# One region per expert for all units: 41 full blocks first, 71 blocks in place of 78, and a reordered attention slot

## The chip, the cores and the metric

One core of a Trainium2 chip runs the whole program. The metric is the device time of one launch in microseconds (us), as the median of several runs.

## The reference

Sixteen sequences of 256 query rows (128 wide) attend to 1601 context rows each, then pass a mixture of eight experts, two per row:

```python
x = x + xattn(layernorm(x), ctx, mask)      # Q, K, V projections, masked softmax over 1601 keys
xn = rms_norm(layernorm(x), norm_scale)
scores_topk, idx = top_k(xn @ w_router.T, 2)
weights = softmax(scores_topk)
u, gate = split(moe_linear(xn, idx, w_up))  # each row goes to its two experts, 128 -> 2 x 256
down = moe_linear(u * silu(gate), idx, w_down)   # 256 -> 128
x = x + layernorm(x) + sum(down * weights)
```

## The kernel before

The work has two phases. In the first the 32 **units** (128 query rows each, two per sequence) go through attention, one per **slot**. In the second the rows, sorted by expert, go through the experts in **blocks** of 128 rows.

**A slot on each engine.** Every engine has a list of its own, written out by hand, and works through it in order; semaphores tie them together. In slot u TensorE (PE, `slot`, from L1279) runs: the 12 score products of unit u+1 (L1235); a transpose of `kept` of unit u-2 (L1294); the value product of unit u-1 (L1298); the transposes of unit u's probabilities, in groups `turn(i, k, 0)` to `turn(i, k, 3)` (L1251, 4, 4, 4 and 1 tiles), with the router product (L1277) between the first two; the products with the context, `times_ctx` 0 to 3 (L1269). In even slots it also prepares the next sequence: two transposes (L1212), the query product L1218 and two products with a one-column operand (L1220), which give the query side of the bias.
ScalarE (ACT) runs in its slot: `kept` of unit u-2 (L684); in odd slots the split of the next context (L749); the copy `xnt` of the transpose L1294 (L716); `base_all` (L689); then the copies of the turned groups 0, 1, 2 into SBUF (L723), and the exponentials of unit u+1 (L700). The change doesn't touch ACT's list.
VectorE (DVE) runs the maximum over the scores (L860), the norms, the router's top two, the split of the queries `gt_high`, `gt_low` (L843, L848), with `qbk` between them (L846), and the copy of group 3 (L991).
GpSimd (POOL) counts the choices (L548, L552) and scatters each unit's rows with their two gates to `rows_in` in DRAM, two indirect DMAs per unit (L577).

**The dispatch.** The units fall into two groups of 24 and 8. Each group has its own `rows_in`, with a region per expert; the rows of an expert stand packed in it. So each group ends with up to one partly filled block per expert: 2x24+7 = 55 and 2x8+7 = 23 blocks, 78 in all. For each group DVE works out which expert owns a block and where it starts (`table_blocks`, `table_owners`, `table_starts`): for the first in slots 28, 29 and 30, for the second in block steps 14, 16 and 17. The rest of each last block is overwritten with filler rows by SyncE (SP): `fill_rest` once per group, and `fill_end` for each of the eight experts, at an address that SP must first load from the table (L436).

**A block** m is loaded by SP (`load_block`, L455, into 12 buffers), turned by PE (L1356), split by ACT (L770) and DVE (L1152), multiplied with the expert's weights (L1383), put through the gate by ACT (L780) and DVE (L1174, L1179), turned again (L1400) and multiplied (L1411) two and three steps later; ACT scales the result (L793) and POOL scatters it to `parts` (`send_result`, L638). A load of block m waits for the scatter of block m-12. The last four attention slots (31 to 34, of which only 31 has a full slot) are run inside block steps 0, 2, 5 and 8, and the last unit's rows are scattered at POOL's step 11.

**The end.** SP loads the results of four units at a time (`load_parts`, L469), DVE adds the two choices (L1161) and the base (L1166), SP stores (L474). Three of these eight sums are made inside the block steps from step 65 on, the others behind them; the last two need every block.

## Time and profile before

| | us |
|---|---|
| median of 3 runs | 459.26 (456.94 to 460.4) |
| the profiled execution | 460.92 |
| its span from the first to the last instruction | 459.2 |

| engine | busy us in the span |
|---|---|
| PE, matmul | 397.4 (87%) |
| PE, weight load | 359.9 (78%) |
| DVE | 320.1 (70%) |
| ACT | 286.6 (62%) |
| POOL | 241.4 (53%) |

The profile shows one execution. Its views are: busy time by stage (windows), the instructions in order of time (timeline), the chain of waits that ended last, groups of instructions by line, and DMAs by line. A timeline row gives start, duration, engine, line, operation, output and inputs, how many, and in brackets the idle time before it and what ended it.

### The profile page before, as it was taken

To read this page: it belongs to the slowest core of one execution; us is meant where nothing else is said; L and a number is where in the kernel's file an instruction comes from. 1 tells how busy PE (TensorE), PEld (TensorE's weight loads), DVE (VectorE), ACT (ScalarE), POOL (GpSimd) and SP (SyncE) were. 2 spreads that over 40 slices of the span, in tenths; PEclk is the share of its full clock that TensorE was granted. 3 is DMA by queue.
4 is the path that set the end of the run, shared out by engine and by line. 5 is a ranking of instruction groups with operands and counts; after the bars stand their busy time and mean duration, and the time that the engine had idled before them with its cause. 6 is when DMAs were issued, how large, how long until landed. Compare 5 with 4: busy or idle time off the path is not lost.

```text
span 459.2 us, 10305 instructions
## 1 busy us (share of the span) xinstructions
PE 397.4 (87%) x2742; PEld 359.9 (78%) x2742; DVE 320.1 (70%) x1294; ACT 286.6 (62%) x674; POOL 241.4 (53%) x383
## 2 busy tenths in 40 slices
PE   2479999999999999999999998187989999999960
PEld 2468899899899999999989987175878788888750
DVE  2456787887878888878878788036676676767772
ACT  1145767767667767767676656036666677777650
POOL 1063233556566566565665654116677766566670
PEclk9979999999999999999999999568899999999995
DMA  4942662573573484385276250311233653338716
GB/s 140 316 155 88 211 203 93 207 233 111 198 254 109 175 277 131 128 277 176 90 272 218 75 131 17 93 37 40 61 84 86 160 123 89 83 88 259 213 64 212
DMA packets 60823, 68.59 MB, mean 149 GB/s; under 512 B 6224, under 2 KB 52320, under 8 KB 60768
## 3 DMA queue, kind: packets, MB, share of 16 engines
q1 hardware_dynamic: 56192, 58.45, 40.7%
q0 software_dynamic: 4544, 9.38, 6.1%
q8 instruction: 25, 0.41, 0.4%
q14 instruction: 30, 0.25, 0.2%
q10 hardware_dynamic: 32, 0.10, 0.1%
HBM read 54.35 MB, written 13.57 MB: 148 GB/s over the span
## 4 chain that ended last, share of the span: by engine, by line
PE 67%; DVE 7%; issue 7%; DMA 7%; ACT 6%; POOL 3%; SPq 2%; POOLq 0%; ACTq 0%; DVEq 0%
PE ps L1269 18%; PE ps L1235 13%; PE ps L1383 11%; PE ps L1251 7%; PE ps L1411 6%; PE ps L1400 3%; PE ps L1356 2%; ACT attention L723 2%; DMA ctxt_in<-ctx_cols 2%; POOL parts L638 2%; DMA parts<-mbias,blk_x 2%; PE ps L1218 2%; DVE gt_high L843 2%; PE ps L1212 1%; PE ps L1220 1%
## 5 line engine op out<-in xcount | busy, mean ns | idle before, releaser
L1269 PE MATMUL ps<-attention,ctx_sb 128*128 128x128 f32 (+1 forms) x832 | 115.1, 280 | 7.6 <-ACT attention L723 3.9
L1269 PEld LDWEIGHTS ps<-attention,ctx_sb 128*128 128x128 f32 (+1 forms) x832 | 102.7, 193 | 14.0 <-issue 7.6
L638 POOL DMA_INDIRECT parts<-mbias,blk_x x78 | 78.1, 1001 | 38.8 <-ACT mbias L793 28.9
L577 POOL DMA_INDIRECT rows_in<-kept,place x64 | 81.3, 1270 | 20.3 <-issue 19.2
L723 ACT ACTIVATE attention<-ps 128x512 f32<-128x512 f32 x96 | 56.5, 597 | 38.2 <-PE ps L1251 36.4
L536 POOL TENSOR_TENSOR rstd<-ve,minus_half 128x2 f32<-128x2 f32 x32 | 23.5, 733 | 88.2 <-DVE ve L919 88.2
L1251 PE MATMUL ps<-ident,attention 128*128 128x128 f32 (+1 forms) x416 | 68.7, 281 | 0.0
L860 DVE CUSTOM_DVE_ANT_0 attention<-ps,mbias 128x1608 f32<-128x1608 f32 x32 | 58.6, 1832 | 6.3 <-issue 6.3
L700 ACT ACTIVATE attention<-attention,ebias 128x1601 f32<-128x1601 f32 x32 | 52.0, 1624 | 9.6 <-DVE ebias L878 9.6
L1174 DVE SCALAR_TENSOR_TENSOR mbias<-mbias,ps 128x256 f32<-128x256 f32 x78 | 32.8, 420 | 34.9 <-ACT mbias L780 34.2
L1235 PE MATMUL ps<-ctxt_high,gt_high 128*128 128x402 f32 x128 | 48.4, 378 | 9.2 <-DVE wr_sb L1092 6.2
L1251 PEld LDWEIGHTS ps<-ident,attention 128*128 128x128 f32 (+1 forms) x416 | 51.7, 150 | 0.0
L780 ACT ACTIVATE mbias<-ps 128x256 f32<-128x256 f32 x78 | 30.0, 384 | 32.6 <-PE ps L1383 32.6
L1411 PE MATMUL ps<-wdn_sb,mbias 128*128 x312 | 49.3, 282 | 0.0
L1235 PE MATMUL ps<-ctxt_high,gt_low 128*128 128x402 f32 x128 | 45.4, 354 | 0.0
L1235 PE MATMUL ps<-ctxt_low,gt_high 128*128 128x402 f32 x128 | 45.3, 354 | 0.0
L1411 PEld LDWEIGHTS ps<-wdn_sb,mbias 128*128 128x128 f32 x312 | 42.1, 196 | 0.6 <-issue 0.4
L1383 PE MATMUL ps<-wup_high,xt_high 128*128 x78 | 39.5, 506 | 0.7
L1356 PE MATMUL ps<-ident,blk_x 128*128 128x128 f32 x78 | 22.6, 289 | 14.3 <-DMA blk_x<-rows_in 11.5
L1179 DVE SCALAR_TENSOR_TENSOR mbias<-mbias,ps 128x256 f32<-128x256 f32 x78 | 32.8, 421 | 2.7
L517 POOL TENSOR_TENSOR rstd<-ve,minus_half 128x2 f32<-128x2 f32 x16 | 11.4, 714 | 41.3 <-DVE ve L824 41.3
L1152 DVE TENSOR_TENSOR xt_low<-ps,xt_high 128x128 fp32r<-128x128 f32 x78 | 22.7, 291 | 14.6 <-ACT xt_high L770 14.3
(135 smaller groups left out, 824.0 us busy)
## 6 DMA issues: line engine op xcount, KB each, us to landing
ctxt_in<-ctx_cols SPq DMA_DIRECT2D x16, 800.5 KB, 6.3
mbias<-mbias_dram SPq DMA_DIRECT2D x16, 800.5 KB, 5.5
ctx_sb<-ctx_rows SPq DMA_DIRECT2D x16, 768.0 KB
blk_x<-rows_in SPq DMA_DIRECT2D x78, 65.0 KB, 1.9
attention<-parts SPq DMA_DIRECT2D x8, 512.0 KB, 5.0
x_in<-x SPq DMA_DIRECT2D x16, 128.0 KB, 4.5
wup_in<-w_up_t SPq DMA_DIRECT2D x8, 256.0 KB, 4.9
out<-base_all SPq DMA_DIRECT2D x8, 256.0 KB, 3.0
```

The costliest lines, as they stand in the source:

```text
L577: pool.indirect_dma_start(rows_in[g], bass.IndirectOffsetOnAxis(ap=place[:, c, u:u + 1], axis=0), kept[:, u % KEPT, c], None).then_inc(s_s ...
L638: pool.indirect_dma_start(parts, bass.IndirectOffsetOnAxis(ap=blk_x[:, m % XR, D:D + 1].bitcast(I32), axis=0), blk_y[:, m % YR], None).the ...
L700: act.activation(probs[:, k % 2], scores[:, 0:SK], ACT.Exp, bias=ebias[:, k:k + 1], scale=SCALE, accum_out=esum[:, k:k + 1]).then_inc(s_ex ...
L723: act.activation(probs_t[:, g * BANK:(g + 1) * BANK], ps_turn[:, g % 2], ACT.Copy).then_inc(s_pt_act, 1)
L860: dve.tensor_tensor_reduce(out=scores.rearrange("p (c w) -> p c w", c=SCORE_CHUNKS), in0=ps_scores, in1=mbias[:, j].rearrange("p (c w) -> ...
L1174: dve.scalar_tensor_tensor(sg[:, m % 2], th[:, m % 2], 1.0, ps[:, 2 + m % 2, H:H2], ALU.add, ALU.mult).then_inc(s_sg, 1)
L1179: dve.scalar_tensor_tensor(hid[:, m % 2], sg[:, m % 2], 0.5, ps[:, 2 + m % 2, 0:H], ALU.mult, ALU.mult).then_inc(s_h, 1)
L1235: last = pe.matmul(ps_scores[:, c], queries[:, j, (k % 2) * P:(k % 2 + 1) * P], keys[:, j, c * CW:(c + 1) * CW], start=m == 0, stop=m == l ...
L1251: last = pe.transpose(ps_turn[0:n, g % 2, (t - 4 * g) * P:(t - 4 * g + 1) * P], probs[:, k % 2, t * P:t * P + n], ident[:])
L1269: last = pe.matmul(ps_o[:, 0:P], ctx_sb[0:n, j, t], probs_t[0:n, t * P:(t + 1) * P], start=t == 0, stop=t == KT - 1)
L1383: last = pe.matmul(ps[:, 2 + m % 2], rows[:, m % 2], weights[:, bass.ds(e, 1)].rearrange("p a h -> p (a h)"), start=n == 0, stop=n == len( ...
L1411: last = pe.matmul(ps[:, (1, 6)[m % 2], 0:D], hid_t[:, (m - 3) % 2, c * P:(c + 1) * P], wdn_sb[:, bass.ds(e, 1), c].rearrange("p a d -> p ...
```

## The change

There is one `rows_in` for all 32 units, with one region per expert. After 24 units there are 48 blocks' worth of rows, so that at least 48-7 = 41 blocks are full whatever the router chose; these 41 (`FULL`) are run first. The rest, 30 blocks, are tabled when the last 8 units are in, and these rows fill up the blocks that were partial. 2x32+7 = 71 blocks in all. The first 41 need no filler: the eight `fill_end` move from ahead of block 0 to between the loads of blocks 29 to 36. The first table is made in slots 28 and 29; the second, in steps 14, 16 and 17, sorts 24 segments (three per expert) instead of 8. `load_parts` of the first 24 units starts at load 64 of 71 (before: 67 of 78), and one of the eight sums is made inside the block steps (before: three).

Beside it stand the swaps: the query side of the bias is made by DVE with two multiply-and-sum instructions over 129 columns (`query_bias`) and no longer by PE (L1220); PE's `turn` 0 goes ahead of the `kept` transpose, `turn` 1 ahead of the router product, and `turn` 3 ahead of `times_ctx` 1.

```diff
-    GB = [TOP_K * n + E - 1 for n in GU]
-    NB = sum(GB)
+    FIRST_UNITS = UNITS * 3 // 4
+    NB = TOP_K * UNITS + E - 1
+    FULL = TOP_K * FIRST_UNITS - E + 1
+    COVERED = FULL + 2 * (E - 1) + 1
+    SEGMENTS = 3 * E
-    FILL_LOAD = 28
-    SUM_STEP = GB[0] + 10
-    SUMMED_EARLY = 6
+    FILL_LOAD = FULL - E - 4
+    PART_LOAD = COVERED + 8
+    SUM_STEP = COVERED + 10
+    SUMMED_EARLY = 2
...
             def load_block(m):
-                if m == FIRST_BLOCK[g]:
-                    sp.wait_ge(s_fill[g], 16 * (E + 1))
...
+                if m == 0:
+                    sp.wait_ge(s_owner, 1)
+                    scattered(FIRST_UNITS)
+                if m == FULL:
+                    sp.wait_ge(s_fill, 16 * (E + 1))
+                    scattered(UNITS)
...
-            fill_rest(0)
-            for e in range(E):
-                fill_end(0, e)
+            fill_rest()
             for m in range(NB):
                 load_block(m)
-                if m == FILL_LOAD:
-                    fill_rest(1)
-                if FILL_LOAD < m <= FILL_LOAD + E:
-                    fill_end(1, m - FILL_LOAD - 1)
-                n = m - GB[0] - XR
-                if 0 <= n < GU[0] // CH:
+                if FILL_LOAD <= m < FILL_LOAD + E:
+                    fill_end(m - FILL_LOAD)
+                n = m - PART_LOAD
+                if 0 <= n < FIRST_UNITS // CH:
                     load_parts(CH * n, CH)
...
-                dve.tensor_scalar(qbk[:, j], ps_misc[:, SQ:SQ + QT], side_sb[:, 2:3], None, ALU.add).then_inc(s_qbk, 1)
...
+            def query_bias(i, j):
...
+                take_waits(5)
+                for t in range(QT):
+                    last = dve.tensor_tensor_reduce(out=xn1_wqbk[:, t], in0=xn1[:, j, t], in1=wqbk_rows[:], scale=1.0, scalar=0.0,
+                                                    op0=ALU.mult, op1=ALU.add, accum_out=qbk[:, j, t:t + 1])
+                last.then_inc(s_qbk, 1)
...
                 if is_unit(u) and prep:
                     last_probs_t(i, k)
+                if prep:
+                    query_bias(*nxt)
...
+                if u == FIRST_UNITS + 4:
+                    table_full()
+                if u == FIRST_UNITS + 5:
+                    table_rows(0, FULL, E)
...
             def prep_gt(i, j):
                 pe.wait_ge(s_xtc, b + 1)
-                pe.matmul(ps_misc[:, 0:SQ], wqk_sb[:], xt_sb[:], start=True, stop=True)
-                for t in range(QT):
-                    last = pe.matmul(ps_misc[:, SQ + t:SQ + t + 1], xt_sb[:, t * P:(t + 1) * P], side_sb[:, 1:2],
-                                     start=True, stop=True)
-                last.then_inc(s_gt, 1)
+                pe.matmul(ps_misc[:, 0:SQ], wqk_sb[:], xt_sb[:], start=True, stop=True).then_inc(s_gt, 1)
```

What this does to PE's list in an odd slot, from the last score product on, stands before as

```order
L1235 MATMUL ps<-ctxt_high,gt_low 128x402
L1294 MATMUL ps<-ident,kept 128x128
L1298 MATMUL ps<-wv_sb,o_t 128x128
L1251 MATMUL ps<-ident,attention 128x128 x4
L1277 MATMUL ps<-wr_sb,xnt 128x8
L1251 MATMUL ps<-ident,attention 128x128 x4
L1269 MATMUL ps<-attention,ctx_sb 128x128 x4
```

and in the changed kernel (other line numbers: L1273 scores, L1289 probabilities, L1334 `kept`, L1307 context) as

```order
L1273 MATMUL ps<-ctxt_high,gt_low 128x402
L1289 MATMUL ps<-ident,attention 128x128 x4
L1334 MATMUL ps<-ident,kept 128x128
L1338 MATMUL ps<-wv_sb,o_t 128x128
L1289 MATMUL ps<-ident,attention 128x128 x4
L1315 MATMUL ps<-wr_sb,xnt 128x8
L1307 MATMUL ps<-attention,ctx_sb 128x128 x4
```

Four transposes of probabilities moved from behind the `kept` transpose to ahead of it, and four more ahead of the router product.

On SP's list, the last rows ahead of the first block load stand before as follows (the first two of them are the last of eight such pairs, one per expert)

```order
L437 ISA
L438 DMA rows_in<-filler 128x130
L451 TENSOR_LOAD start_row
L454 ISA
L455 DMA blk_x<-rows_in 128x130
```

and in the changed kernel (L408 and L409 load the last expert's weights, L434 is `fill_rest`) as

```order
L408 DMA wup_in<-w_up_t 128x512
L409 DMA wdn_sb<-w_down_t 128x2x128
L434 DMA rows_in<-filler 128x7x130
L460 TENSOR_LOAD start_row
L463 ISA
L464 DMA blk_x<-rows_in 128x130
```

The eight fills and the load of their addresses are gone from this place.

On DVE, block steps 16 and 17 with the second table stand before as

```order
L1152 TENSOR_TENSOR xt_low<-ps,xt_high 128x128
L1174 SCALAR_TENSOR_TENSOR mbias<-mbias,ps 128x256
L1179 SCALAR_TENSOR_TENSOR mbias<-mbias,ps 128x256
L1134 TENSOR_TENSOR past<-blocks_end,count_f 128x184
L1136 TENSOR_REDUCE owner_f<-past 128x23
L1137 TENSOR_SCALAR owner<-owner_f 128x23
L1152 TENSOR_TENSOR xt_low<-ps,xt_high 128x128
L1174 SCALAR_TENSOR_TENSOR mbias<-mbias,ps 128x256
L1179 SCALAR_TENSOR_TENSOR mbias<-mbias,ps 128x256
L1141 TENSOR_TENSOR past<-past,jump 128x184
L1143 TENSOR_REDUCE start_f<-past 128x23
L1144 SCALAR_TENSOR_TENSOR start_row<-count_f,start_f 128x23
```

and in the changed kernel (without the three rows of block work at the top) as

```order
L1167 TENSOR_TENSOR past<-begins,count_f 128x720
L1169 TENSOR_REDUCE owner_f<-past 128x30
L1171 TENSOR_TENSOR turns<-past 128x30
L1172 SCALAR_TENSOR_TENSOR owner_f<-turns,owner_f 128x30
L1174 TENSOR_SCALAR owner<-owner_f 128x30
L1194 TENSOR_TENSOR xt_low<-ps,xt_high 128x128
L1216 SCALAR_TENSOR_TENSOR mbias<-mbias,ps 128x256
L1221 SCALAR_TENSOR_TENSOR mbias<-mbias,ps 128x256
L1180 TENSOR_TENSOR past<-past,jump 128x720
L1181 TENSOR_REDUCE start_f<-past 128x30
L1182 SCALAR_TENSOR_TENSOR start_row<-count_f,start_f 128x30
```

The four wide instructions go from 184 to 720 columns, and two short ones are new.

## Rows read from the trace of the kernel before

**Rows 1.** Windows by stage: stretch and length, then busy us (count) per engine, PEclk, DMA.
```profile
120.00:280.00 160.00, 154.41 (x1175) 147.34 (x1174) 129.75 (x614) 112.87 (x217) 95.53 (x165) 1.00 0.51 169
285.00:296.00 11.00, 0.35 (x2) 0.18 (x1) 0.92 (x3) 0.48 (x4) 3.65 (x8) 0.67 0.26 73
296.00:306.00 10.00, 8.25 (x36) 7.16 (x36) 3.11 (x19) 3.88 (x9) 0.00 (x0) 0.51 0.32 69
366.00:420.00 54.00, 54.00 (x354) 46.45 (x353) 37.87 (x106) 41.82 (x140) 33.80 (x36) 1.00 0.43 113
452.00:457.00 5.00, 0.00 (x0) 0.00 (x0) 2.77 (x4) 0.00 (x0) 0.00 (x0) 0.50 0.98 343
```
**Rows 2.** Timeline of PE, odd slot 27, behind the scores.
```profile
255.24 0.27 PE L1294 MATMUL ps<-ident,kept 128*128 128x128 f32 x1
...
255.57 0.60 PE L1251 MATMUL ps<-ident,attention 128*128 128x128 f32 x4
256.00 0.29 PE L1277 MATMUL ps<-wr_sb,xnt 128*128 128x8 f32 x2
...
257.01 0.46 PE L1269 MATMUL ps<-attention,ctx_sb 128*128 128x128 f32 x2 [0.23 <-ACT attention L723]
```
**Rows 3.** Timeline of ACT, the same slot.
```profile
255.54 0.28 ACT L716 ACTIVATE xnt<-ps 128x128 f32<-128x128 f32 x1
...
256.26 1.15 ACT L723 ACTIVATE attention<-ps 128x512 f32<-128x512 f32 x2
```
**Rows 4.** Timeline of PE and DVE, even slot 26; last row: slot 28.
```profile
246.32 0.28 PE L1294 MATMUL ps<-ident,kept 128*128 128x128 f32 x1
...
248.22 1.08 PE L1269 MATMUL ps<-attention,ctx_sb 128*128 128x128 f32 x8
...
250.90 0.50 PE L1220 MATMUL ps<-side_sb,xt_sb 128*128 128x1 f32 x4
...
251.44 0.48 DVE L843 TENSOR_SCALAR gt_high<-ps,side_sb 128x256 fp32r<-128x256 f32 x1 [0.19 <-PE ps L1220]
...
252.69 0.49 PE L1269 MATMUL ps<-attention,ctx_sb 65*128 65x128 f32 x2 [0.23 <-DVE attention L991]
...
263.01 0.27 PE L1294 MATMUL ps<-ident,kept 128*128 128x128 f32 x1
```
**Rows 5.** Groups by line, DVE's maximum: count, busy us, mean ns, idle before.
```profile
L860 DVE CUSTOM_DVE_ANT_0 attention<-ps,mbias 128x1608 f32<-128x1608 f32 x32 | 58.6, 1832 | 6.3 <-issue 6.3
```
**Rows 6.** The chain that ended last, from slot 30 to block 0: start, us.
```profile
286.01 0.73 SPq L436
...
290.65 2.75 DMA rows_in<-filler
...
293.91 1.76 DMA blk_x<-rows_in
```
**Rows 7.** Timeline of POOL: the second scatter of unit 23.
```profile
278.43 1.04 POOL L577 DMA_INDIRECT rows_in<-kept,place  x1 [0.16 <-issue]
```
**Rows 8.** DMAs by line: count, median us from issue to landing.
```profile
rows_in<-kept,place POOLq DMA_INDIRECT x64, 3.1
```
**Rows 9.** Timeline of DVE: a wide table instruction at two sizes, and a short one.
```profile
277.45 0.61 DVE L1134 TENSOR_TENSOR past<-blocks_end,count_f 128x440 f32<-128x440 f32 x1
...
339.75 0.17 DVE L1130 TENSOR_SCALAR jump<-blocks 128x8 f32<-128x8 f32 x1
...
342.94 0.34 DVE L1134 TENSOR_TENSOR past<-blocks_end,count_f 128x184 f32<-128x184 f32 x1
```
**Rows 10.** Timeline of PE: first up-product of blocks 20, 30, 66 and 77.
```profile
348.00 0.49 PE L1383 MATMUL ps<-wup_high,xt_high 128*128 x1
...
365.41 0.50 PE L1383 MATMUL ps<-wup_high,xt_high 128*128 x1
...
420.52 0.50 PE L1383 MATMUL ps<-wup_high,xt_high 128*128 x1
...
440.26 0.49 PE L1383 MATMUL ps<-wup_high,xt_high 128*128 x1
```

More of the change, by code:

```diff
@@ new lines, in fill_end, with scattered @@
+            def fill_end(e):
+                if e == 0:
+                    sp.wait_ge(s_owner, 2)
+                    sp.load(end_regs, row_end[0:1])
+                row = sp.snap(end_regs[e], min_val=0, max_val=E * REGION - P)
+                sp.dma_start(rows_in[bass.ds(row, P)], filler[:, e]).then_inc(s_fill, 16)
+            def scattered(units):
+                for r in range(KEPT):
+                    sp.wait_ge(s_scat[r], 16 * TOP_K * len(range(r, units, KEPT)))
+            def load_block(m):
+                k = m % CH
+                if m == 0:
[4 more added lines that the diff above has]
+                    scattered(UNITS)
+                if k == 0 or m == FULL:
+                    n = min(CH - k, (FULL if m < FULL else NB) - m)
+                    sp.load(start_regs[k:k + n], start_row[0:1, m:m + n])
@@ L462, in load_parts @@
+                if u in (0, FIRST_UNITS):
+                    for m in range(done - XR, done):
                         sent(sp, m)
@@ L490, in _ @@
                 store(n)
-            for u in range(GU[0], UNITS, CH):
+            for u in range(FIRST_UNITS, UNITS, CH):
                 load_parts(u, CH)
@@ L1101, in then @@
                 dve.wait_ge(s_plan, planned[0])
-            TABLED = [FIRST_UNIT[g] // 2 + GU[g] // 2 + 2 for g in range(GROUPS_D)]
             def find_places(b):
@@ new lines, in order_segments @@
+            def order_segments(n):
+                then(dve.tensor_tensor_scan(begins[:, 1:n + 1], ones[:, 0:n], segments[:, 0:n], 0.0, ALU.mult, ALU.add))
+                then(dve.tensor_tensor(offsets[:, 0:n + 1], starts[:, 0:n + 1], begins[:, 0:n + 1], ALU.subtract))
+                then(dve.scalar_tensor_tensor(offsets[:, 0:n + 1], offsets[:, 0:n + 1], float(P), regions[:, 0:n + 1], ALU.mult,
+                                              ALU.add))
+                then(dve.tensor_tensor(jump[:, 0:n], offsets[:, 1:n + 1], offsets[:, 0:n], ALU.subtract))
@@ new lines, in table_starts @@
+            def table_starts(first, end, n):
+                js = end - first
+                passed = past[:, 0:js * n].rearrange("p (j s) -> p j s", s=n)
+                then(dve.tensor_tensor(passed, passed, jump[:, 0:n].unsqueeze(1).broadcast_to([P, js, n]), ALU.mult))
+                then(dve.tensor_reduce(start_f[:, 0:js], passed, AX.X, ALU.add))
+                dve.scalar_tensor_tensor(start_row[:, first:end], count_f[:, first:end], float(P), start_f[:, 0:js], ALU.mult,
+                                         ALU.add).then_inc(s_owner, 1)
@@ L1147, in split_block, with table_rows @@
+            def table_rows(first, end, n):
+                table_owners(first, end, n)
+                table_starts(first, end, n)
             def split_block(m):
```

243 lines of the change are left out of this document (115 added, 128 removed).

## The prediction

> **What bounds the kernel now.** I read the windows by stage first [rows 1]. In the attention phase PE shows 154.4 us of matmul in 160, so it looks like the bound; DVE (129.8) and ACT (112.9) have room. Between 285 and 296 PE shows 0.35 us in 11: a hole. From 296 to 306 its granted clock is 0.51 of full, the lower of the two levels (1.2 of 2.4 GHz), after that idle stretch. From 366 to 420 PE is busy throughout: the blocks are PE's, at its full clock.
>
> Then the places where these stretches begin. The chain of waits through the hole [rows 6] goes by SP: it loads the eight row ends at 286.01, issues eight fills one after the other (3.9 us, the last at 290.65), waits 2.75 us for the last to land, and only then fetches block 0 (293.91, 1.76 us). PE takes it up at 295.7: of the 0.35 us in that window nearly all is this, so PE had ended slot 30 by 285.1.
>
> In an odd attention slot the timeline of PE and that of ACT have to be laid side by side [rows 2, 3]. PE ends the `kept` transpose at 255.51 and ACT's copy of it starts at 255.54; in ACT's fixed list the first copy of turned probabilities comes two instructions later (256.26), though these were turned by about 256.0; PE then stands idle for 0.23 us until that copy is there, at 257.01. So from the `kept` transpose to the first context product a chain of 1.77 us (257.01 - 255.24) runs through ACT, and PE's own work in it is only just shorter.
>
> **The change part by part.**
>
> *Turn 0 ahead of the `kept` transpose.* Turn 0 takes PE 0.43 us (256.00 - 255.57) [rows 2]. ACT's list is not changed: it still wants `xnt` first. So the `kept` transpose, and the whole chain of 1.77 us behind it, starts 0.43 us later, and what PE does meanwhile isn't more than before. In an odd slot the context products start 0.43 us later: **+0.43**.
>
> In an even slot the first context product comes 1.90 us behind the `kept` transpose (248.22 - 246.32) [rows 4], held by PE's own work; now the chain sets it, at 0.43 + 1.77 = 2.20: +0.30. From there to the last context product, at 252.69, the chain goes through the query product, L1220, and DVE. L1220 goes (0.50 us in its row, an estimated 0.35 without the overlap at its end), but turn 3 (one tile, 0.11 as each of turn 0's four) is now ahead of the query product, so `gt_high` would come 0.24 earlier against the first context product: +0.06 in all. But DVE's list comes to `gt_high` behind the router's work and the maximum, all of which hang on products that PE now makes 0.43 later; DVE had 0.19 us of idle time there [rows 4], so it follows by 0.43 - 0.19 = 0.24. I take **+0.25** (bounds 0.06 and 0.43).
>
> Slots 2 to 29 are 14 pairs, and slot 30 is like an odd one: 14 x 0.68 + 0.43 = **+10.0 us**. The bounds: nothing, if PE finds in the slot what it loses in the wait, and 14 x 0.86 + 0.43 = 12.5.
>
> *Query bias on DVE.* Two sums over 129 columns, and a short wait carrier, per even slot. The trace shows this kind of instruction only at 1608 columns, 1.83 us; the DVE row nearest in size has 184 columns and 0.34 us [rows 5, 9]. Bounds 0.3 and 1.83; I take 0.3 each, the nearer row. 15 x 0.7 us then lie in DVE's idle time, 30 us in 160 [rows 1]: nothing. At the start of the program they cost what the shorter PE preparation saves.
>
> *The hole.* Block 0 needs its table and the scatters of 24 units, no fill. The table is now ready in slot 29 and no longer in slot 30. Unit 23's second scatter was issued at 278.43 [rows 7] and scatters land in 3.1 us [rows 8], so about 281.6; DVE's extra table work ahead of it (in slot 28 two more wide instructions at 0.34 and four short ones at about 0.2, 1.5 us [rows 9], of which DVE's waits hide a part) moves it to 282.5; the load of the start rows and block 0 itself (0.3 + 0.2 + 1.76) bring it in by 284.8. PE ended slot 30 at 285.1, with the shift above 0.4 later. So of 295.7 - 285.1 = 10.6 us I leave 0.3 for reading the owners: **-10.3**. Bounds: -7.2, if the scatters take twice as long to land, and -10.6.
>
> *The clock.* From 296 to 306 PE did 8.25 us at the lower level [rows 1]. Without the idle stretch in front, the same work takes half: -4.1 if all of it were on the path; some lies beside ACT's copies. **-3.3** (0 to -4.1).
>
> *Filler and SP's queue.* Eight fills move between the loads of blocks 29 to 36, 0.53 us each on SP (3.9/7) [rows 6]. Behind them stand the loads of blocks 30 to 37; loads run up to 12 blocks ahead of PE, 18 us, so this costs nothing; without that cover up to 4.2. The load of block 41 waits for these fills and the last scatters: both are over some 8 blocks earlier. At load 64 SP waits for block 55's scatter, three blocks beyond the one that this load needs anyway (4.6 us), with load 65 queued behind it: again out of the 18 us.
>
> *The second table.* It stands between two steps' work on DVE and PE waits for the next split row, so it counts in full. A wide instruction takes 0.34 us at 184 columns and 0.61 at 440, 1.05 ns per column [rows 9]. Before: 64, 64 and four times 184, 864 columns; after: 256, 256 and four times 720, 3392. 2528 x 1.05 ns = 2.7 us, with five short instructions more at 0.17 plus a wait on the step before, some 0.25: +3.9. Part of it replaces another wait: blocks 20 to 30 took 365.41 - 348.00 = 17.4 us [rows 10] where ten at the later pace take 15.3. There PE waited for loads and results behind POOL's queue, which was still catching up and so gives 2.1 us back when PE comes later: **+1.8** (bounds 0 and 3.9).
>
> *Seven blocks.* Blocks 30 to 66 took 55.11 us for 36 steps: 1.531 each [rows 10], PE-bound [rows 1]. 7 x 1.531 = **-10.7**.
>
> *Two sums fewer inside the steps.* Blocks 66 to 77 took 19.74 us, 11 steps, where 16.84 is the pace: 2.9 for three sums and three additions, 0.48 each. Four go: **-1.9**.
>
> *The end.* Those four run behind the last block on DVE, 0.69 each (2.77 for four) [rows 1], so ten instead of six, 7 us; the sums over the last results run behind 452, 12 us after the last block's product at 440.3, so they are hidden. But two more stores of 262 KB then stand in the queue beside the last loads, at 343 GB/s with the DMA engines 0.98 busy [rows 1]: **+1.5** (0 to 1.5).
>
> Sum: +10.0 - 10.3 - 3.3 + 1.8 - 10.7 - 1.9 + 1.5 = -12.9. The profiled execution took 460.92, 1.7 outside its span; from it 448.0. It stands 1.7 above the median of the runs shown, and I take the difference to the median: 459.26 - 12.9 = **446.4 us**.
>
> **The rivals.**
>
> *The swaps cost nothing or gain* (chance 0.24). For it: PE is the busiest engine of the attention phase, and 15 x 0.35 us of its work go. Against it: ACT's list and the row that shows PE idle for ACT. Without the +10.0 the time is 436.4; with 15 x 0.35 gained, 431. The Trainium skill ("Perfetto Trace Analysis", Identifying the Most-Contended Engine) says that the engine with the highest occupancy is to be optimized first, and by this rule less work on PE is a shorter phase; the same section says that matmul busy time is a poor measure of how close PE is to its limit. By the first the time would be the 431 just named; the chain through ACT speaks for the warning.
>
> *The blocks are fed late or stay slow* (0.13). Block 0's rows 3.1 us later than I say, the clock at its lower level as before (3.3), the table without the 2.1 given back: 446.4 + 8.5 = 455. For it: the clock had fallen well within the hole (its mean there is 0.67 [rows 1]), and the first block steps let PE wait for ACT and DVE too. Against: the late attention slot behind them keeps PE busy.
>
> *DVE becomes the bound of attention: slower than before* (0.05). If each of the two sums takes what the wide form takes, 1.83 us [rows 5], an even slot adds 3.7 us to DVE, which had 3.2 idle in a pair of slots (30.25 x 16.7/160; a pair is 263.01 - 246.32 = 16.7 [rows 4]) [rows 1] and can't use all of it, since its list waits for the value product and the queries. With 2 us of that unusable the pair grows by 3.7 - 1.2 = 2.5: 14 x 2.5 = 35, and 459.3 + 35 - 22.9 = 471. It decides from a pair that grows by more than 22.9/14 = 1.6 us.
>
> **How the numbers follow.** The forecast has 0.58; its own range, from the bounds of the attention term and the table, is 441 to 451. The rivals have 0.24, 0.13 and 0.05. To leave out no more than 2 in 10 the range reaches into the first rival's 436 and the second's: 433 to 454. A difference of over 1% (4.6 us) is about what a measurement tells from none. Faster by more: the forecast and the first rival, and half of the second, 0.89; within 1%: the other half, 0.06; slower 0.05.
>
> **What would show it.** Right: in the changed profile the first context product still comes 1.77 us behind the `kept` transpose in an odd slot, and now in an even one too, with PE idle some 0.6 us ahead of it in the odd one for L723; a pair of slots takes 17.4 us and not 16.7; the reduction over 129 columns shows about 0.3; block 0 starts within 1 us of slot 30's end, with PEclk at full behind it; blocks 30 to 65 at 1.53. Wrong: a pair of 16.7 or less (then 436), or a PE that waits on `blk_x` behind block 40 or 64.

## The result and the profile after

| | before | after |
|---|---|---|
| median, us | 459.83 (4 runs, 456.94 to 461.31) | 446.27 (4 runs, 445.29 to 448.47) |
| profiled execution | 460.92, span 459.2 | 445.29, span 443.5 |

The changed kernel takes 0.9733 of the time of the kernel before (95% interval 0.9699 to 0.9768): 13.6 us less by the medians. The forecast was 446.4 us, with its own range of 441 to 451.

The windows by stage of the changed kernel (stretch and length, then busy us and count of PE, PEld, DVE, ACT, POOL, then PEclk, DMA share, GB/s), which answer to [rows 1]:

```profile
120.00:280.00 160.00, 145.06 (x1085) 138.84 (x1084) 127.19 (x627) 107.57 (x207) 96.53 (x160) 1.00 0.52 172
280.00:296.00 16.00, 14.07 (x110) 13.44 (x109) 13.19 (x66) 9.99 (x22) 7.29 (x13) 1.00 0.18 44
296.00:306.00 10.00, 8.39 (x59) 6.90 (x58) 5.28 (x30) 4.87 (x15) 4.95 (x11) 1.00 0.21 52
...
360.00:405.00 45.00, 45.00 (x302) 39.35 (x301) 32.40 (x91) 35.76 (x121) 28.82 (x30) 1.00 0.35 93
409.00:425.00 16.00, 13.98 (x83) 10.89 (x82) 9.81 (x26) 9.90 (x33) 8.80 (x9) 1.00 0.70 246
```

Three things are to be seen. In attention PE's matmuls are busy for 145.1 us of 160 and no longer 154.4: PE waits more, though it was the engine that was spared. The hole is gone: in the 16 us in which slot 30 ends and block 0 begins, PE has 14.1 us of work. The clock stays at 1.00 behind it, where it was 0.51. And in the last stretch before the end PE is busy for only 14.0 of 16 us: a new wait.

PE's first row of block 0, its turn, shows the hole in the kernel before, 10.64 us of idle time, and none in the changed one (before, then changed):

```profile
295.71 0.47 PE L1356 MATMUL ps<-ident,blk_x 128*128 128x128 f32 x1 [10.64 <-DMA blk_x<-rows_in]
```
```profile
294.34 0.30 PE L1391 MATMUL ps<-ident,blk_x 128*128 128x128 f32 x1
```

The changed kernel's timelines of an odd slot, first PE and then ACT, beside [rows 2, 3]:

```profile
211.68 0.27 PE L1334 MATMUL ps<-ident,kept 128*128 128x128 f32 x1
...
212.01 0.60 PE L1289 MATMUL ps<-ident,attention 128*128 128x128 f32 x4
...
213.28 1.13 PE L1307 MATMUL ps<-attention,ctx_sb 128*128 128x128 f32 x8 [0.54 <-ACT attention L724]
...
219.92 0.33 PE L1334 MATMUL ps<-ident,kept 128*128 128x128 f32 x1
```
```profile
211.99 0.28 ACT L717 ACTIVATE xnt<-ps 128x128 f32<-128x128 f32 x1 [0.47 <-PE ps L1334]
...
212.55 1.07 ACT L724 ACTIVATE attention<-ps 128x512 f32<-128x512 f32 x2
```

From the `kept` transpose to the first context product it is now 1.60 us (213.28 - 211.68), 0.17 less than the 1.77 of before; PE waits 0.54 us there, not 0.23. The slot takes 8.24 us (219.92 - 211.68), where most odd slots of the kernel before take 7.68. The even slot ahead of it takes 9.15 (211.68 - 202.53; before, mostly 8.92), so that a pair takes 17.39 and not 16.60. In that even slot PE waits at another place (PE, then DVE):

```profile
202.53 0.33 PE L1334 MATMUL ps<-ident,kept 128*128 128x128 f32 x1
...
204.24 0.41 PE L1254 MATMUL ps<-ident,xn 128*128 128x128 f32 x2 [0.60 <-issue]
204.49 1.06 PE L1307 MATMUL ps<-attention,ctx_sb 128*128 128x128 f32 x8
```
```profile
203.98 0.16 DVE L944 FIND_INDEX8 top_i<-top,ps 128x8 uint32<-128x8 f32 x1
```

The mark `issue` means that the profile shows no releaser. In the kernel's text the two transposes at L1254, for the next sequence, wait until DVE has read the router's product for the last time; that is this `FIND_INDEX8`, which ends at 204.14. In the kernel before, four transposes of probabilities (turn 1) stood between the router's product and these two. Now they stand ahead of both, and PE has nothing to do meanwhile. (That this is the wait is read from the kernel's text and these times.)

The changed kernel's first up-products of blocks 0, 14, 20, 30, 63 and 70, for [rows 10]:

```profile
295.69 0.50 PE L1418 MATMUL ps<-wup_high,xt_high 128*128 x1
...
329.49 0.49 PE L1418 MATMUL ps<-wup_high,xt_high 128*128 x1
...
344.46 0.50 PE L1418 MATMUL ps<-wup_high,xt_high 128*128 x1
...
359.57 0.50 PE L1418 MATMUL ps<-wup_high,xt_high 128*128 x1
...
409.12 0.49 PE L1418 MATMUL ps<-wup_high,xt_high 128*128 x1
...
423.45 0.49 PE L1418 MATMUL ps<-wup_high,xt_high 128*128 x1
```

Blocks 14 to 20, in which the second table is made, take 14.97 us where they took 11.24; blocks 20 to 30 take 15.11 for 17.41. Then 33 steps at 1.50, and the last seven take 14.33, two each where 1.5 is the pace. What PE waits for there, from 404 to 424 (us in total, times, the longest):

```profile
PE ps L1391 <- DMA blk_x<-rows_in: 1.8, 2, 1.1
```

These are the loads of the last blocks. On SP's queue (SPq) they stand between the loads of `parts`. Here are the load of block 64, the first load of `parts` and the load of block 65; then PE's turns of blocks 64 and 65:

```profile
402.05 0.33 SPq L464 DMA_DIRECT2D blk_x<-rows_in  x1
406.40 0.33 SPq L478 DMA_DIRECT2D attention<-parts  x1
406.93 0.33 SPq L464 DMA_DIRECT2D blk_x<-rows_in  x1
```
```profile
409.10 0.27 PE L1391 MATMUL ps<-ident,blk_x 128*128 128x128 f32 x1
410.65 0.27 PE L1391 MATMUL ps<-ident,blk_x 128*128 128x128 f32 x1
```

Block 64 was fetched 7.05 us ahead of its turn (409.10 - 402.05). SP then stood still for 4 us, and block 65 had 3.72 us. The DMA view of 404 to 424 shows how long the loads take (KB each, median us from issue to landing):

```profile
attention<-parts SPq DMA_DIRECT2D x6, 512.0 KB, 7.0
blk_x<-rows_in SPq DMA_DIRECT2D x6, 65.0 KB, 4.6
```

A block's load lands after 4.6 us here; ahead of block 0 it took 1.76 [rows 6].

### The profile page after: what moved, and what is told of

Its sections match the earlier page's. It is cut to its first block and busy times, and to the rows that moved or that the text cites. A ratio compares the mean times of both kernels' runs of the same rounds, so it can differ in the third digit from the quotient of the medians.

```text
span 443.5 us, 9911 instructions
## 1 busy us (share of the span) xinstructions
PE 372.8 (84%) x2608; PEld 341.4 (77%) x2608; DVE 321.6 (73%) x1349; ACT 275.5 (62%) x646; POOL 237.8 (54%) x377
## 3 DMA queue, kind: packets, MB, share of 16 engines
q0 software_dynamic: 4320, 8.92, 6.0%
## 5 line engine op out<-in xcount | busy, mean ns | idle before, releaser
L1307 PE MATMUL ps<-attention,ctx_sb 128*128 128x128 f32 (+1 forms) x832 | 114.2, 279 | 15.2 <-ACT attention L724 8.9
L1307 PEld LDWEIGHTS ps<-attention,ctx_sb 128*128 128x128 f32 (+1 forms) x832 | 102.5, 191 | 20.3 <-issue 10.4
L641 POOL DMA_INDIRECT parts<-mbias,blk_x x71 | 69.9, 984 | 35.1 <-ACT mbias L794 26.7
L574 POOL DMA_INDIRECT rows_in<-kept,place x64 | 68.9, 1077 | 20.4 <-issue 10.8
L1289 PE MATMUL ps<-ident,attention 128*128 128x128 f32 (+1 forms) x416 | 61.0, 273 | 0.0
L701 ACT ACTIVATE attention<-attention,ebias 128x1601 f32<-128x1601 f32 x32 | 52.1, 1629 | 10.2 <-DVE ebias L889 10.0
L1273 PE MATMUL ps<-ctxt_high,gt_high 128*128 128x402 f32 x128 | 48.7, 381 | 9.6 <-DVE wr_sb L1105 6.2
L1216 DVE SCALAR_TENSOR_TENSOR mbias<-mbias,ps 128x256 f32<-128x256 f32 x71 | 29.9, 421 | 29.0 <-ACT mbias L781 29.0
L1289 PEld LDWEIGHTS ps<-ident,attention 128*128 128x128 f32 (+1 forms) x416 | 49.5, 141 | 1.5
L1273 PE MATMUL ps<-ctxt_high,gt_low 128*128 128x402 f32 x128 | 45.9, 359 | 0.0
L1273 PE MATMUL ps<-ctxt_low,gt_high 128*128 128x402 f32 x128 | 45.7, 357 | 0.0
L1446 PE MATMUL ps<-wdn_sb,mbias 128*128 x284 | 44.1, 278 | 0.0
L781 ACT ACTIVATE mbias<-ps 128x256 f32<-128x256 f32 x71 | 27.3, 384 | 25.6 <-PE ps L1418 25.3
L907 DVE SCALAR_TENSOR_TENSOR x<-ps,rsum,x 128x128 f32<-128x128 f32 x32 | 11.2, 351 | 37.9 <-PE ps L1338 19.7
L1446 PEld LDWEIGHTS ps<-wdn_sb,mbias 128*128 128x128 f32 x284 | 37.2, 191 | 0.7 <-issue 0.4
L1418 PE MATMUL ps<-wup_high,xt_high 128*128 x71 | 34.7, 489 | 0.2
L1273 PEld LDWEIGHTS ps<-ctxt_high,gt_high 128*128 128x128 f32 x128 | 25.2, 197 | 10.8 <-issue 10.8
L1221 DVE SCALAR_TENSOR_TENSOR mbias<-mbias,ps 128x256 f32<-128x256 f32 x71 | 29.9, 421 | 2.4
```

The costliest lines, as they stand in the source:

```text
L574: pool.indirect_dma_start(rows_in, bass.IndirectOffsetOnAxis(ap=place[:, c, u:u + 1], axis=0), kept[:, u % KEPT, c], None).then_inc(s_scat ...
L641: pool.indirect_dma_start(parts, bass.IndirectOffsetOnAxis(ap=blk_x[:, m % XR, D:D + 1].bitcast(I32), axis=0), blk_y[:, m % YR], None).the ...
L701: act.activation(probs[:, k % 2], scores[:, 0:SK], ACT.Exp, bias=ebias[:, k:k + 1], scale=SCALE, accum_out=esum[:, k:k + 1]).then_inc(s_ex ...
L781: act.activation(th[:, m % 2], ps[:, 2 + m % 2, H:H2], ACT.Tanh, scale=0.5).then_inc(s_th, 1)
L1216: dve.scalar_tensor_tensor(sg[:, m % 2], th[:, m % 2], 1.0, ps[:, 2 + m % 2, H:H2], ALU.add, ALU.mult).then_inc(s_sg, 1)
L1273: last = pe.matmul(ps_scores[:, c], queries[:, j, (k % 2) * P:(k % 2 + 1) * P], keys[:, j, c * CW:(c + 1) * CW], start=m == 0, stop=m == l ...
```

## The experiments

Times are medians; the ratios are to the kernel before on the same chip, whose medians were 458.4 us (runs 1, 2, 3 and 7), 457.7 (4, 5, 6 and 8) and 458.4 (9 to 11).

**1. The turns back in their places.** PE's `slot` of the kernel before, in the changed kernel:

```diff
-                if is_unit(u):
-                    turn(i, k, 0)
                 if is_unit(u - 2):
                     pe.wait_ge(s_xn2, u - 1)
...
                 if is_unit(u):
-                    turn(i, k, 1)
+                    turn(i, k, 0)
                 if is_unit(u - 2):
                     route(i, k - 2)
+                if is_unit(u):
+                    turn(i, k, 1)
...
                     turn(i, k, 2)
-                    turn(i, k, 3)
                     times_ctx(i, k, 1)
...
                 if is_unit(u):
+                    turn(i, k, 3)
                     times_ctx(i, k, 2)
```

> The changed kernel with TensorE's four groups of turns back in the places they had before (turn 0 behind the value product, turn 1 behind the router's product, turn 3 behind the query product); the query bias stays on VectorE. Theory (the swap of turn 0 delays the kept transpose, and with it ScalarE's whole list, by 0.43 us a slot): a pair of attention slots falls from 17.4 back to 16.6 us or a little less, the attention phase is some 9 us shorter, the hole ahead of block 0 stays closed, and the time is 437 (435 to 439). Rival one (the 9 us come from the query bias on VectorE): the pair stays at 17.4 and the time at 446. Rival two (turn order shortens attention, but block 0's rows come no earlier): the pair is 16.6, but a hole of some 9 us is back ahead of block 0 and the time stays at 446.

Measured: 437.4 us, ratio 0.9545 (0.9509 to 0.9582). Odd slots take 7.68 us again and even ones 8.62, a pair 16.30. Slot 30's end comes 10.2 us earlier, and no hole opens behind it. So the swaps of the turns cost some 9 us by the medians, and the query bias costs nothing: with the turns as before, the pair is 0.3 us shorter than before, near the 0.35 us estimated for L1220. The 10.2 us don't all last: in this profile the granted clock is 0.83 in the 10 us from block 0's turn on, where the changed kernel's is 1.00, and 3.0 us are lost again by block 14. Six slots of each kernel by groups, the changed kernel and this run (busy us, mean ns, then idle time before them):

```profile
L1307 PE MATMUL ps<-attention,ctx_sb 128*128 128x128 f32 (+1 forms) x156 | 21.5, 279 | 2.8 <-ACT attention L724 1.6 <-DVE attention L1002 1.2
L1254 PE MATMUL ps<-ident,xn 128*128 128x128 f32 x6 | 1.2, 286 | 1.8 <-issue 1.8
```
```profile
L1307 PE MATMUL ps<-attention,ctx_sb 128*128 128x128 f32 (+1 forms) x156 | 21.4, 278 | 1.5 <-DVE attention L1002 1.1 <-ACT attention L724 0.2
L1254 PE MATMUL ps<-ident,xn 128*128 128x128 f32 x6 | 1.2, 286 | 0.3
```

The wait for ACT's first copy, 0.54 us in each of three odd slots, goes from 1.6 to 0.2 us. The wait of the even slots ahead of L1254 goes from 1.8 to 0.3. That for DVE's copy of the last group stays (0.36 us in each even slot).

**2. Turns 0 and 1 alone, in the kernel before.** `turn(i, k, 0)` ahead of the `kept` transpose and `turn(i, k, 1)` ahead of `route`; query bias and turn 3 as before.

> The kernel before with one edit alone: turn 0 ahead of the kept transpose and turn 1 ahead of the router's product, as in the changed kernel; the query bias stays on TensorE, turn 3 stays behind the query product. Theory: an odd slot grows from 7.7 to 8.2 us and an even one from 8.9 to about 9.2, the attention phase by some 9 to 10 us; the hole only moves, and the time is 469 (467 to 471). Rival (the swap of turns is free, the loss comes from the query bias or from turn 3): the pair stays at 16.6 and the time at 459 to 460.

Measured: 464.4 us, ratio 1.0138 (1.0107 to 1.0169): 1.4% longer, beyond the noise. Even slots grow from 8.92 to 9.33, odd ones from 7.68 to 7.95, a pair by 0.68. The direction is the theory's, the time 3 us under its range; block 0 comes 7.6 us later, and the slots and blocks behind it ran faster than in the profiled execution before (on that, see the clock below). The odd slot is at 7.95, not the 8.2 of the changed kernel, so 0.29 us of its growth there was still without a cause. The even slots have the 0.60 us of idle time ahead of the two transposes here too, and the kernel before has 0.1. No run moves turn 0 or turn 1 alone, so how the loss splits between the two isn't known.

**3. ACT's copy of group 0 first.** In the changed kernel the copy of the first turned group goes ahead of `xnt` and `base_all` on ACT.

```diff
-                if is_unit(u - 2):
-                    act.wait_ge(s_rt, u - 1)
...
-                    add_skip(u - 2)
                 wait(act, s_pv, min(u, UNITS) if isinstance(u, int) else u)
                 for g in range(GROUPS - 1):
                     if is_unit(u):
                         act.wait_ge(s_turned, GROUPS * u + g + 1)
...
+                    if g == 0 and is_unit(u - 2):
+                        act.wait_ge(s_rt, u - 1)
...
+                        add_skip(u - 2)
```

> The changed kernel with one edit on ScalarE: its copy of the first turned group comes ahead of the copy of the turned kept row (xnt) and of base_all, so that ScalarE takes up first what TensorE now turns first. Theory (it was only ScalarE's unchanged list that made the swap of turn 0 costly): the TensorE wait of some 0.5 us ahead of the first context product goes, the pair falls from 17.4 to 16.6 or below, and the time is 437 or less, down to 433. Rival (the loss lies in TensorE's own order, or in the longer way to the router through xnt): the pair stays within 0.2 of 17.4 and the time within 3 us of 446.

Measured: 453.2 us, ratio 0.9881 (0.9832 to 0.993). The theory fell: the wait for the first copy is gone, but the pair grew to 17.79, all of it in the odd slots (8.24 to 8.65). The timelines of DVE in an odd slot of the changed kernel and of this run show what `xnt` is needed for:

```profile
212.78 0.17 DVE L939 MAX8 top<-ps 128x8 f32<-128x8 f32 x1 [0.16 <-issue]
```
```profile
253.09 0.17 DVE L938 MAX8 top<-ps 128x8 f32<-128x8 f32 x1 [0.57 <-issue]
...
253.47 1.83 DVE L870 CUSTOM_DVE_ANT_0 attention<-ps,mbias 128x1608 f32<-128x1608 f32 x1
```

The router's top two need the router's product, which needs `xnt`; and in DVE's list they stand ahead of the maximum over the next unit's scores, on which the exponentials hang. A later `xnt` holds up the maximum by 0.41 us more (0.57 for 0.16), and ACT now waits for it (2.1 us in six slots for `ebias`). The odd slot grows by the same 0.41. So there are two chains out of the `kept` transpose, one to the context products and one by the router into DVE's list; turn 0 ahead of the transpose delays both. That no order on ACT alone could give both back isn't shown: the next `kept` transpose at the end of these slots is held up, here as in the changed kernel, by the wait that run 4 is about (PE is idle for 0.59 us ahead of it in this run), and the two edits were not run together.

**4. GpSimd's scale out of VectorE's way.** In the changed kernel, three timelines at the end of the same odd slot (POOL, DVE, ACT):

```profile
217.46 1.77 POOL L545 TENSOR_TENSOR scale<-rstd,ones 128x1 f32<-128x1 f32 x1
```
```profile
217.34 1.85 DVE L987 TENSOR_TENSOR ctxt_low<-ctxt_in,ctxt_high 128x1601 fp32r<-128x1601 f32 x1
```
```profile
219.27 0.60 ACT L685 ACTIVATE kept<-x,shift,rstd 128x256 f32<-128x256 f32 x1 [1.06 <-POOL scale L545]
```

An instruction on one column takes 1.77 us and ends with DVE's subtraction; ten of the 32 do. In the kernel before it stood just ahead of the subtraction (POOL, then DVE) and took 0.19:

```profile
211.43 0.19 POOL L540 TENSOR_TENSOR scale<-rstd,ones 128x1 f32<-128x1 f32 x1
```
```profile
211.47 1.83 DVE L976 TENSOR_TENSOR ctxt_low<-ctxt_in,ctxt_high 128x1601 fp32r<-128x1601 f32 x1
```

The edit makes DVE wait until the scale is there:

```diff
                 if prep:
+                    if is_unit(u - 2):
+                        dve.wait_ge(s_coef, u - 1)
                     split_ctxt(*nxt)
```

> The changed kernel with one wait more on VectorE: in the even slots that prepare a batch, its wide subtraction (ctxt_low, 1601 columns) waits until GpSimd has made the scale of the unit before. Theory (in the changed kernel the subtraction starts 0.1 us ahead of GpSimd's scale, which then takes 1.77 us instead of 0.19 until the subtraction is over; ScalarE's kept and TensorE's transpose wait for it): the scale takes 0.2 us again, odd slots fall from 8.24 to about 7.95, and 14 of them give 4 us: 442 (441 to 444). Rival (the scale is late for another reason, or the extra wait costs VectorE what it saves): odd slots stay at 8.2 and the time at 446 to 448.

Measured: 444.3 us, ratio 0.9712 (0.9678 to 0.9747). The interval overlaps the changed kernel's, so the time alone doesn't show a gain; the trace does. The scale takes 0.19 us everywhere, as here in an odd slot (POOL, then DVE):

```profile
215.31 0.19 POOL L545 TENSOR_TENSOR scale<-rstd,ones 128x1 f32<-128x1 f32 x1
```
```profile
215.53 1.83 DVE L987 TENSOR_TENSOR ctxt_low<-ctxt_in,ctxt_high 128x1601 fp32r<-128x1601 f32 x1 [0.25 <-POOL scale L545]
```

Odd slots take 7.99 and block 0's first product comes 3.0 us earlier. I had expected 4: 14 slots, where ten were held up.

**5. The hole put back.** In the changed kernel the first table is made in slot 30 (`u == FIRST_UNITS + 6`), and SP issues seven fills of spare rows and waits for them ahead of block 0.

```diff
                 if m == 0:
                     sp.wait_ge(s_owner, 1)
+                    sp.wait_ge(s_fill, 16)
+                    for e in range(E - 1):
+                        sp.dma_start(rows_in[E * REGION + e * P:E * REGION + (e + 1) * P], filler[:, E + e]).then_inc(s_fill, 16)
+                    sp.wait_ge(s_fill, 16 * E)
                     scattered(FIRST_UNITS)
```

> The changed kernel with the hole ahead of block 0 put back: the first table is made one slot later (slot 30, as before), and seven fills of spare rows are issued and waited for between that table and the load of block 0. Theory (the hole was table in slot 30 plus fills, and the low clock behind it came from TensorE's idle time): block 0's first product comes 8 to 10 us later, the granted clock in the 10 us behind it falls to about half, and these and the next 14 blocks' steps take 3 to 6 us more: 459 (456 to 462). Rival one (the clock behind the hole is not set by it): the hole alone, 455. Rival two (the later end of slot 30 covers table and fills): 446 to 449.

Measured: 458.3 us, ratio 1.0007 (0.9992 to 1.0022): the whole gain is gone. Pieces of its chain of waits, and two windows:

```profile
295.10 0.22 DVE start_row L1186
...
298.12 3.32 DMA rows_in<-filler
...
302.15 1.73 DMA blk_x<-rows_in
```
```profile
295.00:304.00 9.00, 0.08 (x1) 0.08 (x1) 0.27 (x2) 0.00 (x0) 2.54 (x5) 0.56 0.29 79
304.00:314.00 10.00, 9.11 (x54) 7.86 (x55) 4.25 (x26) 3.93 (x10) 1.64 (x4) 0.71 0.28 69
```

The table ends at 295.3, the fills land at 301.4 (298.12 + 3.32), block 0 at 303.9. Its first product comes at 303.92 and not at 294.34: 9.6 us. The granted clock is 0.56 in the hole and 0.71 in the 10 us behind it, and block 9's first product comes 12.1 us later, 2.5 more than the hole itself. The last up-product comes 12.5 us later.

**6. The second table in pieces.** Seventeen pieces in steps 14 to 30, wide instructions in thirds of 240 columns, in place of the three steps that hold it all.

```diff
-                if m == LAST_RANK + 3:
-                    table_all()
-                if m == LAST_RANK + 5:
-                    table_owners(FULL, NB, SEGMENTS)
-                if m == LAST_RANK + 6:
-                    table_starts(FULL, NB, SEGMENTS)
+                if 0 <= m - LAST_RANK - 3 < len(TABLE_PIECES):
+                    TABLE_PIECES[m - LAST_RANK - 3]()
```

> The changed kernel with the second table cut into 17 pieces, one behind the work of each of the steps 14 to 30 (wide instructions in thirds of 240 columns), in place of three steps that hold all of it. Row ends are told to SyncE by a semaphore of their own. Theory (the three table steps hold TensorE up for about 3.7 us, and VectorE has 0.4 us free in each step): blocks 14 to 30 take 2 to 4 us less and the time is 443 (441.5 to 444.5). Rival (what the table holds up in these blocks is given back behind it, since loads and results catch up anyway): 445 to 447.

Measured: 446.5 us, ratio 0.9746 (0.9711 to 0.9781): the rival, no gain. Blocks 16 to 21 are turned within 8.56 us where the changed kernel took 13.48. But blocks 21 to 25 then take 10.17 for 6.07, and PE waits for a block's load there, once:

```profile
PE ps L1439 <- DMA blk_x<-rows_in: 1.8, 1, 1.8
```

That wait is 1.8 of the 4.1 us; the rest was not traced. Behind them, up to block 34, a step takes 1.7 us, with a piece in most, where the changed kernel has 1.51. From 16 to 34 it is 34.0 us for 33.1.

**7. The loads of `parts` behind the last block's load.**

```diff
-                n = m - PART_LOAD
-                if 0 <= n < FIRST_UNITS // CH:
-                    load_parts(CH * n, CH)
+            for u in range(0, FIRST_UNITS, CH):
+                load_parts(u, CH)
             for n in range(STORED_EARLY):
```

> The changed kernel with the six loads of parts for the first 24 units behind the load of the last block on SyncE's queue, no longer between the loads of blocks 64 to 70. Theory (the 512 KB bursts hold up the loads and results of the last blocks): blocks 63 to 70 take 11 to 12 us where they took 14.3, TensorE no longer waits for a block's rows there, and the time falls by 2 to 3 us to 443.5. Rival one (the last blocks wait for something else): no change, 446. Rival two (the parts now come too late and the sums and stores at the end wait for them): the blocks are quicker, but the stretch from the last block to the end grows by as much, 446 or more.

Measured: 444.6 us, ratio 0.9715 (0.9675 to 0.9756), again within the changed kernel's interval. In the trace PE waits for no block load from 400 to 424, blocks 62 to 70 are turned within 13.7 us and not 15.6, and the stretch from the last up-product to the end is as long as it was (20.1 us). So 1.9 us of the loss at the end came from the place of these loads.

**8 to 11. Together.** Four kernels combine the edits:

> The three edits that should gain together: turns in the places they had before, the six loads of parts behind the last block's load, and the second table in 17 pieces; 71 blocks and the query bias on VectorE stay. Theory (they lie in three separate stretches and add up: 8.8, 1.6 and 3): 433 (431 to 435). Rival (they overlap, the table's stretch above all): 435 to 436.

Turns back, late loads and the table in pieces: 435.0 us, ratio 0.9489 (0.9431 to 0.9547), on the border of theory and rival; its runs lie between 431.9 and 437.1.

> The changed kernel with turns in the places they had before and the loads of parts behind the last block's load; the second table as in the changed kernel. Theory (the two edits lie in separate stretches and add up, 8.8 and 1.6, and cutting the table into pieces brought nothing): 435.5 (434 to 437), the same within 1 us as the run that has the table in pieces besides. Rival (the pieces did gain, once the attention is short): 437 to 438.

The same with the table in one piece: 434.8, ratio 0.9495 (0.9461 to 0.9528). So the pieces show no gain here either.

> The same (turns of before, late loads of parts) with one edit on VectorE: in even slots its copy of the last turned group comes ahead of gt_high and gt_low, not behind them. Theory (with the query bias gone from TensorE, what sets the end of an even slot is VectorE's list: TensorE waits 0.36 us for that copy ahead of the last context product): this wait goes, even slots fall from 8.62 to about 8.3, 14 of them give 4 to 5 us: 431 (430 to 432.5). Rival (gt_low, now 0.3 us later, or the router's work holds up the slot in its place): even slots stay at 8.6 and the time at 435.

This is the kernel of the run before it with DVE's `last_probs_t` ahead of `prep_gt` in even slots:

```diff
+                if is_unit(u) and prep:
+                    last_probs_t(i, k)
                 if prep:
                     prep_gt(*nxt)
-                if is_unit(u) and prep:
-                    last_probs_t(i, k)
```

Measured: 430.9 us, ratio 0.942 (0.9384 to 0.9456), the fastest of all. Even slots take 8.44, not the 8.3 expected; part of the wait went over to `gt_low`, as the groups of six slots show:

```profile
L1272 PE MATMUL ps<-ctxt_high,gt_high 128*128 128x402 f32 x24 | 8.9, 371 | 0.5 <-DVE gt_low L846 0.5
```

> As the run before it (turns 0 and 1 of before, late loads of parts, the last group's copy ahead of gt_high on VectorE), but turn 3 ahead of the second group of context products, as in the changed kernel. Theory (only the places of turns 0 and 1 cost time; turn 3 alone is free): the same within 1.5 us as with turn 3 in its old place, 431. Rival (turn 3 moves VectorE's list so that its wide subtraction again starts just ahead of GpSimd's scale): odd slots grow by 0.3 us and the time by 4, 435.

With turn 3 early again: 436.0, ratio 0.952 (0.9488 to 0.9552), the rival. Odd slots grow from 7.67 to 8.23, and ten of GpSimd's scales take 1.77 us, as in the changed kernel. So turn 3's new place is what moves DVE's subtraction onto the scale. It costs 5 us here by the medians; in the profiles 2.8 us of this are there by block 0.

## Why the prediction was right

The time was right within 0.2 us. The main mechanisms held, but so near a hit is luck. The forecast's 12.9 us were worked out from the rows of a profiled execution that lay 1.1 to 3.2 us above the medians of before, and taken off a median. The medians, over several executions, lie 13.6 us apart. By the two profiles the difference is 15.7 us of span, with a clock term of 2.6 us that was not foreseen:

| term | forecast | measured | from |
|---|---|---|---|
| attention, swaps | +10.0 | +9.2 | end of slot 30, 285.1 to 294.34 |
| the hole | -10.3 | -10.6 | no wait left ahead of block 0 |
| clock in the late slot | -3.3 | -3.3 | block 0's turn to block 1's up-product, 12.03 to 8.70 |
| the clock, blocks 1 to 14 | not foreseen | -2.6 | 29.02 to 26.45 |
| second table | +1.8 | +1.4 | +3.7 in blocks 14 to 20, -2.3 in 20 to 30 |
| blocks 30 to the last | -12.6 | -11.0 | 74.85 to 63.88 |
| the end | +1.5 | +1.1 | 18.94 to 20.05 |

**Attention.** That turn 0 ahead of the transpose costs time because ACT's list isn't changed was right, and runs 1 and 2 show it from both sides: without the swap 9 us go, with it alone the kernel before becomes slower. The rival by which less work on PE is a shorter phase is out; the part of it that is true, 0.3 us a pair for the query bias, is what run 1 shows. But the sizes of the step were right by a cancellation. I put +0.43 on the odd slot, "and the whole chain of 1.77 us behind it, starts 0.43 us later". The chain became 1.60, because ACT's first copy had itself waited for turn 0 and now follows `base_all` at once; so the swap costs 0.27 there (run 2). Of the other 0.29, GpSimd's scale behind DVE's subtraction is 0.25 (run 4; run 11 shows the same cause), which nothing in the forecast spoke of. In the even slot turns 0 and 1 cost 0.41 and the query bias and turn 3 gave 0.18 back; the forecast had +0.25 for +0.23. But the wait in it was another: PE waits for ACT's copy in the odd slots alone, and in the even ones for DVE's reading of the router's product, ahead of the two transposes of the next sequence. The forecast didn't speak of turn 1 and gave its new place no price. So its sign of "1.77 us behind the `kept` transpose in an odd slot, and now in an even one too" failed, with 1.60 and 1.96 (204.49 - 202.53), while that of a pair of 17.4 us came true.

**The second chain** was in the forecast only as DVE's work, "all of which hang on products that PE now makes 0.43 later". Run 3 shows that it binds as well: where ACT serves the first at the cost of the second, the pair gets longer still. The even slot's wait is a third branch, from the router's product back to PE.

**Hole and clock.** The hole was right in place and size: run 5 puts table and fills back and loses 9.6 us ahead of block 0. The clock was right in place: in all three profiles with a hole (before, runs 2 and 5) it is 0.50 in the first 5 us behind it. Its size isn't shown. The 3.3 us are the difference of two profiles, 12.03 and 8.70; with a hole the same stretch took 9.60 in run 2 and 9.75 in run 5, and run 9, which has no hole, took 11.41, at this clock in the 10 us from block 0's turn on:

```profile
283.23:293.23 10.00, 8.22 (x39) 7.35 (x40) 3.12 (x19) 4.25 (x13) 3.08 (x8) 0.66 0.29 72
```

What run 5 does show is that the hole with all that follows it costs 12 us (458.3 against 446.3), and that without this saving the change would have gained nothing.

**The table.** The gross cost (3.9 forecast, 3.7 measured) and what is given back (2.1 and 2.3) were right, and run 6 shows that "given back" is the word: with the table's cost spread thin, blocks 21 to 25 take 4.1 us longer, part of it a wait for rows that aren't there yet.

**Blocks and end.** Seven blocks fewer gave what was forecast, and a step 0.03 us less besides (1.50 for 1.53), 1 us over 33 steps; but run 2, whose blocks are those of before, shows 1.51 between blocks 34 and 62 too, so that this is not of the change. Against this the last seven blocks took 2.6 us more than the forecast allows them (14.33 for seven steps and two sums of DVE's, 11.7): "again out of the 18 us", in the step on SP's queue at load 64, failed. There were no 18 us of cover. They are the time from the turn of block 52 to that of block 64, 12 steps; but block 64's load waits for block 52's result to be stored, and only 7.05 us were left. Of these the wait for block 55's scatter took 4 us, near the 4.6 that the forecast had named, and a load takes 4.6 us beside those of 512 KB where the forecast knew 1.76. Run 7 takes that wait away and gets 1.9 of the 2.6 us back; the other 0.7 stay open. The wait on `blk_x` behind block 64 had been named as what would show the forecast wrong; it came, and was too small to move the time out of its range.

**Two slips without effect on the sum.** A fill on SP is 0.56 us by the forecast's own quotient (3.9/7), not 0.53. And the lower end of its range, 441, doesn't follow from the bounds that it names: with the attention term at nothing the time is 436.

## What to carry to other kernels

Before an instruction is moved ahead on the engine that waits, follow every chain that leaves the instruction it overtakes, into the fixed lists of the other engines; here one led by ACT to the context products, one by the router into DVE's list, and one from the router back to PE. An idle stretch can cost more than its length (12 us for 9.6 in run 5), so a first batch that needs no late data can pay for a change that loses as much elsewhere. When several edits come in one change, put each back alone: here the turns' new places cost some 9 us beside a gain of 21 without them (458.4 to 437.4), and the same kernel without them, with two small moves more, takes 430.9 us.

## What the hardware showed besides

**GpSimd stands still beside a wide VectorE subtraction.** A one-column GpSimd instruction that starts 0.12 us behind DVE's 1601-column `TENSOR_TENSOR` takes 1.77 us and not 0.19, and ends with it (rows of run 4). In the kernel before it started 0.04 us ahead and was not touched. The Trainium skill ("SBUF — State Buffer", SBUF: two separate sides) says that the port pair shared by DVE and GpSimd is an exclusive lock: of a DVE instruction with two inputs in SBUF and a GpSimd instruction that reads SBUF, the one that starts first holds it for the whole instruction, and the other fully blocks. This trace agrees for the GpSimd instruction, 1.77 us for 0.19 in ten cases; in the other order, in the kernel before, no block of the subtraction is seen (1.83 us, as in run 4). Run 4 shows that the overlap is the cause; that it is the ports, no run here isolates. So a shift of 0.16 us between the two engines' lists, from a PE edit (turn 3, run 11), cost 0.25 us in each such slot.

**The clock falls in the same work in one execution and not in the next.** In the late slots PE is busy for 3.6 of 5 us; then the 5 us behind run at 1.00 in the changed kernel's profile and at 0.69 in that of run 6, whose program is the same up to there in what PE does. The changed kernel:

```profile
303.00:308.00 5.00, 3.60 (x19) 2.27 (x18) 3.17 (x14) 3.00 (x10) 1.99 (x3) 1.00 0.08 27
308.00:313.00 5.00, 4.88 (x29) 3.81 (x29) 3.64 (x19) 3.41 (x12) 3.29 (x8) 1.00 0.07 20
```

Run 6:

```profile
303.00:308.00 5.00, 3.60 (x18) 2.29 (x17) 3.19 (x14) 3.00 (x10) 1.92 (x3) 0.97 0.09 27
308.00:313.00 5.00, 5.00 (x24) 4.27 (x24) 3.16 (x16) 2.98 (x10) 3.35 (x8) 0.69 0.07 20
```

Blocks 2 to 10 took 17.6 us in the one and 20.1 in the other, and 20.2 in the profile of before. So the 2.6 us in blocks 1 to 14 that the comparison of the two profiles puts down to the change need not be of it; the medians, 13.6 us apart and not 15.7, fit this. Of the ten profiles without a hole, seven have a clock of 1.00 in the 10 us from block 0's turn on, and three (runs 1, 8 and 9) 0.83, 0.83 and 0.66; blocks 1 to 14 take between 26.3 and 28.9 us in the ten, and 27.9 to 29.0 in the three with a hole. So a low clock behind block 0 is not the hole's alone. What decides it in a given execution stays open.
